# Two graph layers on eight batches: moving bias set-up, a projection and column sums, and adding fourteen unread matmuls

## What was changed

Five things are changed. The bias set-up on GpSimd and on ScalarE is moved to an earlier place. Batch 1 is normalised by halves, its moments taken by VectorE, as batches 0 and 7 are. Fourteen matmuls of 128 x 512 that nothing reads are put ahead of the product of batch 0, and the row sums of batch 1 are cut after the first chunk instead of the third, with the column sums of batch 1 behind them. Both projections of batch 0 stand between the third and the fourth chunk of the row sums of batch 2. On ScalarE, the copy of the column sum of batch 2 comes ahead of the first `negative` of batch 0.

```diff
-    halved = (0, B - 1)
+    halved = (0, 1, B - 1)
...
             variance1(0)
+            set_up_bias()
             e_parts(0)
...
             lower_part(0, 1)
-            set_up_bias()
             e_parts(2)
             add_bias(2, 0)
             add_bias(2, 1)
-            variance2(1)
+            root2(1, 0)
+            root2(1, 1)
             variance1(3)
...
             row_exponents(2)
-            attend(1)
+            add_attention(1, 0)
+            stats2(1, 0)
+            moments2(1, 0)
+            add_attention(1, 1)
+            stats2(1, 1)
+            moments2(1, 1)
             dots(2, 1)
...
             row_exponentials(1)
+            set_up_bias()
             column_exponentials(1)
...
             relu_centred(3)
-            set_up_bias()
             copy_product(0, 0)
             copy_product(0, 1)
             column_exponentials(2)
+            copy_sum(2)
             negative(0, 0)
-            copy_sum(2)
...
+            def keep_warm(n):
+                for i in range(n):
+                    mm(GT[:, i % 2, :], ones_sb[:], adj_hi[0][:, 0:HT, i % T, :], start=True, stop=True)
...
-            row_sums(1, range(0, 3))
-            column_sums(1)
+            row_sums(1, range(0, 1))
+            keep_warm(14)
             for h in range(2):
                 product(0, h, range(0, HT), (0,))
-            row_sums(1, range(3, CHUNKS))
+            row_sums(1, range(1, CHUNKS))
+            column_sums(1)
+            product(0, 0, range(0, HT), (1,))
             turn_sum(1)
-            product(0, 0, range(0, HT), (1,))
             weighted(1)
...
-            row_sums(2)
+            row_sums(2, range(0, 3))
             pe.wait_ge(bias_ready, 3)
             project(0, 0)
+            project(0, 1)
+            row_sums(2, range(3, CHUNKS))
             column_sums(2)
             turn_sum(2)
             weighted(2)
             spread_projection(2)
-            project(0, 1)
             product_whole(1)
```

## What the kernel has to compute

```python
h = relu(layernorm(x))
XW = h @ W0
s_j, s_i = XW @ a_j, XW @ a_i
den = exp(s_i[:, None] + s_j[None, :] + bias_a)
num = A @ den
att = where(num != 0, den / num, 0)
x = x + A @ (att @ XW) + bias_W
h = relu(layernorm(x))
g = A @ (h @ W1.T) + bias
x = x + where(g >= 0, g, prelu * g)
```

## Where the time went without the edit

| what | value |
|---|---|
| median of 3 runs | 142.83 us (141.92 to 145.81) |
| the profiled execution | 143.55 us, its span 141.7 us |
| TensorE matmuls busy | 120.0 us (85%) |
| VectorE busy | 115.7 us (82%) |
| ScalarE busy | 81.4 us (57%) |
| GpSimd busy | 92.6 us (65%) |
| DMA | 42.44 MB, mean 300 GB/s |

### Its profile

How to read it: one execution, slowest core, us unless ns; L and a number is a source line. 1 busy time by engine, 2 the same in 40 slices (tenths; PEclk the granted TensorE clock), 3 DMA queues, 4 the chain that set the end, 5 groups by cost and what they waited for, 6 DMA issues and landing times.

```text
span 141.7 us, 4530 instructions
## 1 busy us (share of the span) xinstructions
PE 120.0 (85%) x1611; PEld 80.9 (57%) x1624; DVE 115.7 (82%) x623; ACT 81.4 (57%) x219; POOL 92.6 (65%) x195
## 2 busy tenths in 40 slices
PE   0604591699998999999999999999999999999990
PEld 0404381357487744974597459745974596437880
DVE  2569799979987898599998999899989837995453
ACT  4164310694957813992499249924991468386160
POOL 0159615798987898789797899789978705450000
PEclk9999999999999599999999999999999999999999
DMA  4999999999989972999499989994999132103313
GB/s 141 409 435 430 419 421 406 429 412 426 411 290 352 421 305 44 400 409 421 136 377 396 421 301 359 392 434 164 370 412 421 69 148 105 47 0 148 141 39 120
DMA packets 7512, 42.44 MB, mean 300 GB/s; under 512 B 833, under 2 KB 1346, under 8 KB 3394
## 3 DMA queue, kind: packets, MB, share of 16 engines
q1 hardware_dynamic: 6624, 39.32, 70.3%
q10 hardware_dynamic: 866, 2.82, 5.0%
HBM read 37.95 MB, written 4.19 MB: 298 GB/s over the span
## 4 chain that ended last, share of the span: by engine, by line
PE 59%; DMA 18%; ACT 9%; POOL 4%; DVE 4%; issue 2%; SPq 1%; ACTq 0%; DVEq 0%; POOLq 0%
PE GT L784 34%; DMA adj_sb<-adj 15%; PE Y L819 9%; ACT r_sb L573 6%; PE Q L752 6%; PE R L741 3%; DMA x_sb<-x 3%; PE S L761 3%; POOL xb_sb L287 2%; PE S L771 2%; PE GT L799 1%; SPq L196 1%; DVE st_sb L375 1%; POOL rs_sb L246 1%; ACT h_sb L597 1%
## 5 line engine op out<-in xcount | busy, mean ns | idle before, releaser
L784 PE MATMUL GT<-adj_sb,hi_sb 128*128 128x512 bf16 x120 | 32.7, 406 | 1.0 <-ACT hi_sb L604 1.0
L784 PE MATMUL GT<-adj_sb,lo_sb 128*128 128x512 bf16 x120 | 30.8, 387 | 0.0
L597 ACT ACTIVATE h_sb<-x_sb,nb_sb,rs_sb 128x128 f32<-128x128 f32 x64 | 26.2, 481 | 7.6 <-POOL nb_sb L274 7.6
L384 DVE SCALAR_TENSOR_TENSOR prod_sb<-r_sb,WA 128x128 f32<-128x128 f32 x128 | 27.8, 281 | 1.6 <-ACT r_sb L573 1.6
L287 POOL TENSOR_TENSOR xb_sb<-x_sb,rows_sb 128x256 f32<-128x256 f32 x32 | 22.8, 734 | 3.5 <-DVE s_sb L399 2.2
L295 POOL TENSOR_TENSOR lo_sb<-h_sb,hi_sb 128x256 f16<-128x256 f32 x28 | 18.2, 673 | 9.9 <-ACT hi_sb L604 9.5
L741 PE MATMUL R<-e_sb,adj_sb 128*128 128x3 bf16 x512 | 15.3, 165 | 9.3 <-DMA adj_sb<-adj 5.4
L573 ACT ACTIVATE r_sb<-x_sb,nm_sb 128x128 f32<-128x128 f32 x64 | 19.5, 388 | 6.0 <-DVE nm_sb L378 5.4
L741 PEld LDWEIGHTS R<-e_sb,adj_sb 128*128 128x128 bf16 x512 | 14.4, 98 | 12.6 <-issue 7.1
L784 PEld LDWEIGHTS GT<-adj_sb,hi_sb 128*128 128x128 f16 x120 | 11.9, 100 | 16.5 <-issue 2.2
L784 PEld LDWEIGHTS GT<-adj_sb,lo_sb 128*128 128x128 f16 x120 | 11.6, 97 | 15.2 <-DVE lo_sb L463 0.3
(11 more groups left out here) (110 smaller groups left out, 155.4 us busy)
## 6 DMA issues: line engine op xcount, KB each, us to landing
adj_sb<-adj SPq DMA_DIRECT2D x32, 1024.0 KB, 11.6
x_sb<-x SPq DMA_DIRECT2D x8, 512.0 KB, 12.8
out<-out_sb ACTq DMA_DIRECT2D x5, 512.0 KB, 9.8
out<-out_sb SPq DMA_DIRECT2D x2, 512.0 KB, 2.6
out<-out_sb SPq DMA_DIRECT2D x1, 256.0 KB, 2.6
weights_sb<-weights ACTq DMA_DIRECT2D x1, 197.0 KB, 4.1
out<-out_sb SPq DMA_DIRECT2D x1, 128.0 KB, 1.9
out<-out_sb SPq DMA_DIRECT2D x2, 64.0 KB, 1.6
```

The lines of the kernel that those rows point to most:

```text
L384: ins = stt(prod_sb[:, u, :], r1_sb[b % X_RING][:, u, :], ROOT / 2.0, WA[:, i, :], ALU.mult, ALU.mult, accum_out=dots_sb[:, i, u:u + 1])
L597: ins = run(h2_sb[:, u, :], x1_sb[b % X1_RING][:, u, :], ACT.Relu, scale=rs2_sb[s][:, u:u + 1], bias=nb2_sb[s][:, u:u + 1])
L784: ins = mm(GT[:, h, :], (hi_sb, lo_sb)[part][b % RING][:, c, :], adj_hi[b % ADJ_RING][:, HT * h:HT * (h + 1), c, :], start=(c == 0 and par ...
```

## On the chip

Change in run time: +4.4%.

The changed kernel took 149.16 us (median of 4 runs, 148.45 to 151.6) against 142.89 us before: a ratio of 1.0441, 95% interval 1.0358 to 1.0523. It is slower by 4.4%. The ratios leave out runs more than 1.5% above the fastest of the same kernel, here the one of 151.6 us. The profiled execution took 148.45 us with a span of 146.5 us, 4.8 us over the span before. It was the fastest of the four, and the profiled execution before (143.55 us) was above its median, so that what follows accounts for 4.8 of the 6.3 us between the medians.

The account below looks back on a forecast made before the run. TensorE was taken to set the end from 31 us on. Plus 3.5 to 4 us (slip), minus 1 to 2 (projection), up to 1.7 (clock) was given as plus 0.5 to 3.5, about 1.8: 144.6 us, range 142.3 to 147.0.

Parts of the forecast that it names:

- the path through ScalarE: Copy of batch 1's column sum precedes batch 0's second-half normalisation in ScalarE's order; ScalarE slips at least 3.5 us.
- The times along that path: Column sums end near 31.7 us with clock held, last copy near 36.6 us or later, spread projection slips about 2 us.
- VectorE's dots of batch 2: On VectorE: they wait as well through the slip; with more slack than read there, the kernel ends faster, 140.8 us.
- up to 1.7 us for the clock: TensorE idles ahead of the spread projection and perhaps restarts at the lower clock, costing up to 1.7 us.
- The slip: Delay through ScalarE and VectorE from the later column sums of batch 1, entered as plus 3.5 to 4 us.
- The moved projection: One batch 0 projection leaves a low-clock slice (1.92 us against 1.05 us); with copies moved forward, gains 1 to 2 us.
- 1.3 us of VectorE's work: VectorE takes on 1.3 us of batch 1 moments, so batch 1's first product waits for its normalised half.
- a delay of the column sums: Batch 1's column sums, done at 26.56 us before, now come behind eight matmuls and three chunks of row sums.
- what they were for: Unread matmuls, if they hold the clock, shorten the eight matmuls at 27.56 us from 3.60 us to 1.97 us.

## Afterwards

### Why the prediction was wrong

The forecast was 144.6 us, slower by some 1.8 us, within 142.3 to 147.0 us. The kernel took 149.16 us against 142.89 us, 6.3 us more. The direction was right, and so was the path through ScalarE; the sizes on it were not, and the forecast was under a third of what came.

**The main cause, as forecast, was ScalarE's order.** The column sums of batch 1 moved behind the first part of the product and all row sums of batch 1. ScalarE takes the copy of that sum ahead of the second half of batch 0's normalisation, and stood 3.87 us at it. Moving only the column sums, in the kernel before, cost 3.05% (146.87 us). In the changed kernel, putting that copy behind the normalisation and its upper part, and nothing else, brought 149.16 us down to 144.95 us. The Trainium skill, "TensorE: Matmul & The Clock Gate", section "Architectural detail: the array is 16× 32×32, not 1× 128×128", says that ScalarE and VectorE take their queues strictly first in, first out. The 3.87 us of waiting, with the next instruction's inputs ready since 28.32 us, agree.

**The times along that path were well placed.** The column sums were to end near 31.7 us and ended at 31.16 us; the last copy that the spread projection needs was put at 36.6 us and began at 35.95 us; the spread projection was to slip 2 us and slipped 1.61 us, after 2.23 us of idle TensorE. VectorE's dots of batch 2 were to wait, and waited 3.02 us for ScalarE.

**The step that failed is the term "up to 1.7 us for the clock".** Its size is that of one stretch of eight matmuls at the lower rate (3.60 against 1.97 us). In the profiles it was 2.64 us on the 20 matmuls behind the stall (7.16 against 4.52 us) and 1.22 us more on the product of batch 1 (8.92 against 7.70 us), together 3.86 us of the 4.84 us of span. The granted clock was 0.54 from 35 to 42.5 us and 0.57 from 52 to 56 us, where full is 2.4 GHz and half is 1.2 GHz.

**The other terms, and their sum.** The slip was put into the sum at 3.5 to 4 us, though the spread projection was to slip only 2 us; on TensorE it was 1.90 us (1.61 us later, 0.29 us longer). The moved projection was to give 1 to 2 us and gave 0.92 us. The terms were also added up wrongly: 3.5 to 4, minus 1 to 2, plus 0 to 1.7 is 1.5 to 4.7 us, with its middle at 3.1 us, and not 0.5 to 3.5 us with 1.8 us. A slip taken too large and a clock taken too small partly made up for each other. Even 4.7 us falls short of the 6.3 us; in the profile the clock alone made 3.86 us.

**The gain of the projections didn't last.** It was to come from taking one projection out of a slice of low clock. That projection did fall from 1.92 to 1.05 us. But a low stretch then lay on the product of batch 1, which took 1.22 us more. With the moved projections and the early bias set-up alone it went the same way, 0.93 us less and then 1.23 us more, and the kernel took as long as before (1.0033).

**Halving batch 1 was counted as 1.3 us of VectorE's work.** From the attention's addition of batch 1 to the weights of batch 2, VectorE took 9.1 us (37.40 to 46.48) against 6.5 us (35.13 to 41.59), 2.6 us more. In the changed kernel TensorE came to those weights only at 47.80 us and didn't wait for them. With ScalarE's copy moved it came earlier and waited 1.60 us. Two kernels that differ by the halves alone stood at 1.0155 and 1.0033, but in their profiles the difference is a stretch of low clock ahead of the first instruction that differs, so that it can't be put down to the halves. Chunks 1 and 2 of the row sums behind the product, which the forecast counted only as a delay of the column sums, cost about 1 point in one pair of kernels and 1.2 points alone (1.0117, with the early bias set-up), though neither is clear of its interval.

**The unread matmuls did what they were for, and it was worth little.** They cut eight matmuls from 3.60 us to 1.98 us, and alone gained 0.45% (0.6 us). They don't explain the loss: without them the changed kernel took 149.79 us, and stretches of low clock came in kernels without them too.

**What stays open.** Where the low clock falls isn't explained by the stall. With the column sums put back ahead of the product and no unread matmuls, TensorE was busy for all of 34 to 41 us at a granted clock of 0.51, after an idle time of 0.29 us, and that kernel took 146.98 us. With the column sums put back and the unread matmuls kept, 147.09 us, the clock was 0.52 from 104 to 110 us, where no instruction was changed. With ScalarE's copy moved, nothing was low from 31 to 46 us, and the clock was low only from 47 to 51 us. So the 2.9 points that this last edit gives back are a loss of order and of clock together, and no run here separates what in the order brings the clock down. The profile of the changed kernel holds 4.8 of the 6.3 us; the rest is open as well.

The Trainium skill, "TensorE: Matmul & The Clock Gate", section "What's actually happening", says that the low rate is the default and that activity releases it. The 5.37 us of unread matmuls ahead of the first eight at full rate agree with it; the 7 us of busy TensorE at half clock show that a busy engine can be held low as well.

### What to carry to other kernels

Before an instruction is moved on one engine, look up who copies its result and what stands behind that copy in the other engine's fixed order: sixteen matmuls, 0.64 us in all and moved 5 us later, held up 4.9 us of ScalarE's work that didn't need them. Move the consumer along with the producer; here that alone gave back two thirds of the loss. Price each part of a combined change by itself, and look in the profiles whether the difference of two kernels lies where their instructions differ. Don't count it as a gain that an instruction leaves a stretch of low clock: here the next stretch took back 1.22 us where 0.92 us had been gained. Add up the ends of a range term by term before the middle is chosen.

### What the runs showed of the hardware

- The granted clock of the profile doesn't show all slow stretches. In the kernel before, the stretch from 27 to 31 us has a granted clock of 1.00, and its eight matmuls of 128x512 took 3.60 us; eight such took 1.97 us at 35.75 us. With the row sums of batch 1 moved behind the product, the low rate lasted to about 38 us, again at a recorded 1.00. Without the unread matmuls, the changed kernel had a mean granted clock of 0.988, higher than the 0.965 with them, and was no faster (149.79 against 149.16 us).
- The granted clock fell in stretches of some 3 to 7 us in ten of the eleven profiled kernels, at places that moved with small changes of the order. In two kernels whose instructions are the same up to 37 us it was 0.50 from 34 to 37 us in one and 1.00 in the other. The kernel with only the row sums and the early bias set-up moved had no such stretch in its profile before its last slice, and a mean of 0.997.
- The mean granted clock of one kernel differs between its runs, and the span goes with it: the kernel before had a span of 139.9 us at 0.996 and 141.5 us at 0.985. Differences of one per cent between kernels need the clock of each run beside them.
